# Four fused transformer stages on one core: two interleaved halves, with the first block's probabilities times values on DVE

### What is the reference?

```python
def block(x, c, ...):                       # stages 0, 1 and 3 (here blocks 0, 1 and 2)
    sh1, sc1, g1, sh2, sc2, g2 = split(silu(c) @ ada_w + ada_b, 6)
    x = x + g1 * attention(layernorm(x) * (1 + sc1) + sh1)
    return x + g2 * (gelu(modulated_layernorm(x) @ fc1_w + fc1_b) @ fc2_w + fc2_b)

# block 0: 16 heads of 9; attention over the HEADS of one token
attn = softmax(einsum('nthd,ntkd->nthk', q * 9 ** -0.5, k))
out = einsum('nthk,ntkd->nthd', attn, v).transpose(0, 2, 1, 3).reshape(n, t, d) @ proj_w + proj_b
# block 1: q and k normalised over each head, attention over the 32 tokens, exact gelu
# rotation (stage 2), between blocks 1 and 2:
U, _ = qr(P)                                # P is 144 x 64
R = expm(A)                                 # A: skew 64 x 64 of each sequence, from silu(cond) @ W.T + b
z = x @ U
x = x + (z @ R - z) @ U.T
# block 2: attention over the 32 tokens, gelu by tanh
```

### Which lines change?

The attention of one half of the tiles (4 of 8) runs in one stage with the MLP of another half: block 1's first half with block 0's second, and so on, and the MLP of the last half stands alone at the end; each half of the rotation comes behind a stage. In block 0 the chain's 67 steps all lie in its part, the product of probabilities and values is made on DVE (three steps after the scores) and its sum goes to PSUM, and the second operands of the matrix exponential's sums come from PSUM. The layer normalisation is applied on ACT in place of DVE, from a bias and a scale that POOL makes. The diff, cut to its core (the first loop over `st` is PE's, the second DVE's; the list with `scores` is PE's, the one with `spread` and `gelu` ACT's; `multiply_qk` is the query-key product that stays on POOL):

```diff
...
-CH_START, CH_QKV, CH_MOD, CH_GATES = 3, 1, 3, 1
-CH_SUM, CH_EXPM, CH_TAIL, CH_L1 = 2, 2, 0, 0
-
-ISD_STEP = 1 + (PAIR_STEPS + 1 - CH_START - 4 * CH_QKV - CH_MOD - CH_SUM - CH_GATES) // (CH_SUM + CH_EXPM)
-assert ISD_STEP <= T
+CH_START = 3
+
+
+CH_L0 = ((2, 1, 2), (2, 1, 2), (2, 1, 2), (2, 2, 3), (2, 1, 2), (2, 1, 2), (2, 1, 2),
+         (1, 1, 2), (1, 1, 2), (1, 1, 2), (1, 1, 1), (0, 0, 1))
 EXPM = 5 + SQUARINGS
-EXPM_AT = [()] + [(0, 1)] + [(e,) for e in range(2, EXPM)]
+EXPM_FIRST = {3: 0, 4: 2, 5: 4, 6: 6, 7: 8}
+EXPM_SECOND = {3: 1, 4: 3, 5: 5, 6: 7, 7: 9}
...
+            for st in range(L0_END):
+                ch = CH_L0[st]
+                if st in EXPM_FIRST:
+                    expm(EXPM_FIRST[st], ch[0])
+                else:
+                    chain(ch[0])
+                if 0 <= st - 4 < T - 1:
+                    o_transpose(0, st - 4)
+                if st < T:
+                    sum_products(st, ch[1])
+                else:
+                    chain(ch[1])
+                if 0 <= st - 4 < T - 1:
+                    project(0, st - 4)
+                if st == 0:
+                    generators(0)
+                if st == 1:
+                    generators(1)
                     modulation(2)
                     gates_by_sequence(2)
-
+                if st == T:
+                    ln2_transpose(0, 0)
+                if st == T + 1:
+                    ln2_transpose(0, 1)
+                    fc1(0, 0, 0)
+                    fc1(0, 0, 1)
+                if st == T + 2:
+                    fc1(0, 0, 2)
+                    fc1(0, 0, 3)
+                    fc1(0, 0, 4)
+                if st == T + 3:
+                    for t in range(HT):
+                        fc2(0, t)
+                if st in EXPM_SECOND:
+                    expm(EXPM_SECOND[st], ch[2])
+                else:
+                    chain(ch[2])
...
+                qk_transpose(0)
+                fc1(m, k, 0)
+                qk_transpose(1)
+                fc1(m, k, 1)
+                scores(0)
+                fc1(m, k, 2)
+                scores(1)
+                probs_transpose(0)
+                fc1(m, k, 3)
+                scores(2)
+                probs_transpose(1)
+                values(0)
+                fc1(m, k, 4)
+                scores(3)
+                probs_transpose(2)
+                values(1)
+                o_transpose(n, t0)
+                fc2(m, u0)
+                probs_transpose(3)
+                project(n, t0)
+                values(2)
+                fc2(m, u0 + 1)
+                o_transpose(n, t0 + 1)
+                values(3)
+                project(n, t0 + 1)
+                fc2(m, u0 + 2)
+                o_transpose(n, t0 + 2)
+                fc2(m, u0 + 3)
+                project(n, t0 + 2)
+                o_transpose(n, t0 + 3)
+                project(n, t0 + 3)
+                if m == 1:
+                    rotate(k)
+
+            def next_norms(n1, h1, n2, h2):
+
+                ln2_transpose(n2, 2 * h2)
+                ln1_transpose(n1, 2 * h1)
+                ln1_transpose(n1, 2 * h1 + 1)
+                project_qkv(n1, HT * h1)
+                project_qkv(n1, HT * h1 + 1)
+                ln2_transpose(n2, 2 * h2 + 1)
+                project_qkv(n1, HT * h1 + 2)
+                project_qkv(n1, HT * h1 + 3)
+
+            attention_and_mlp(1, 0, 0, 1)
+            next_norms(1, 1, 1, 0)
+            attention_and_mlp(1, 1, 1, 0)
+            next_norms(2, 0, 1, 1)
+            attention_and_mlp(2, 0, 1, 1)
+            next_norms(2, 1, 2, 0)
+            attention_and_mlp(2, 1, 2, 0)
...
+            def skew():
+
+                v.wait_ge(ex_v, 1)
+                v.tensor_tensor(pair_banks(), pair_banks(),
+                                sgn[:].unsqueeze(1).to_broadcast([P, PAIRS, R]), ALU.mult).then_inc(a_ps, 1)
+                v.wait_ge(a_ready, 1)
+                for buf, c, i in ((pol, cf[7], 0), (EF[:, 0], cf[4], 1), (low, 1.0, 2)):
+                    ins = v.scalar_tensor_tensor(out=buf, in0=pair_banks(), scalar=c, in1=eye(i),
+                                                 op0=ALU.mult, op1=ALU.add)
+                ins.then_inc(ex_dve, 1)
...
-            def ln_apply(i, h):
-                v.wait_ge(rstd_ready, 2 * i + h + 1)
-                if i >= 1:
-                    v.wait_ge(xnT_ps, 2 * i + h - 1)
-                for t in range(HT * h, HT * h + HT):
-                    ins = v.tensor_scalar(xn[:, t, :], x[:, t, :], mv[:, t, 0:1], rstd[:, t:t + 1],
-                                          ALU.subtract, ALU.mult)
-                ins.then_inc(xn_ready, 1)
...
+            def weigh_heads(t):
+
+                prod = prod_pv[t % 2].rearrange("p (h d k) -> p h d k", h=HEADS, d=DH)
+                acc = ps[:, Y, 0:D].rearrange("p (h d) -> p h d", h=HEADS)
+                pr = probs4[:, t % 4, :].rearrange("p (h k) -> p h k", h=HEADS)
+                values = qkv[:, t, 2 * D:].rearrange("p (k d) -> p d k", k=HEADS)
+                v.tensor_tensor(prod, pr.unsqueeze(2).to_broadcast([P, HEADS, DH, HEADS]),
+                                values.unsqueeze(1).to_broadcast([P, HEADS, DH, HEADS]), ALU.mult).then_inc(pv_prod, 1)
+                v.wait_ge(pv_prod, t + 1)
+                link(v.tensor_reduce(acc, prod, AX.X, ALU.add))
+                if t >= 2:
+                    v.wait_ge(o_stored, 16 * B * (t - 1))
+                v.tensor_tensor(o_heads[:, t % 2].rearrange("p (h d) -> p h d", h=HEADS), acc,
+                                rinv[:, t % 4, :].unsqueeze(2).to_broadcast([P, HEADS, DH]),
+                                ALU.mult).then_inc(heads_out, 1)
+
...
+            for st in range(L0_END):
+                ch = CH_L0[st]
+                chain(ch[0])
+                if st in EXPM_FIRST:
+                    expm(EXPM_FIRST[st])
+                if 1 <= st <= T:
+                    sum_probs(st - 1)
+                if st == T - 1:
+                    ln2_stats(0, 0)
+                chain(ch[1])
+                if st < T:
+                    shift_scores(0, st)
+                if 0 <= st - 4 < T - 1:
+                    gate1(0, st - 4)
+                if st == T:
+                    ln2_stats(0, 1)
+                if 0 <= st - 3 < T:
+                    weigh_heads(st - 3)
+                if st == 1:
                     modulation(2)
-                    chain(1)
-
+                if st == 2:
+                    skew()
+                if st == T:
+                    ln2_modulate(0, 0)
+                if st == T + 1:
+                    ln2_modulate(0, 1)
+                if st == T + 3:
+                    ln2_stats(0, 2)
+                    for t in range(HT):
+                        gate2(0, t)
+                chain(ch[2])
+                if st in EXPM_SECOND:
+                    expm(EXPM_SECOND[st])
...
-                def weigh_heads(t):
-
-                    prod = prod_pv[t % 2].rearrange("p (h d k) -> p h d k", h=HEADS, d=DH)
-                    if t >= 2:
-                        v.wait_ge(o_stored, 16 * B * (t - 1))
-                    v.wait_ge(pv_prod, t + 1)
-                    dst = o_heads[:, t % 2].rearrange("p (h d) -> p h d", h=HEADS)
-                    for i in range(2):
-                        hs = slice(HC * i, HC * i + HC)
-                        link(v.tensor_reduce(dst[:, hs], prod[:, hs], AX.X, ALU.add))
-                        chain(share(CH_EXPM, i, 2))
-                    v.tensor_tensor(dst, dst, rinv[:, t % 2, :].unsqueeze(2).to_broadcast([P, HEADS, DH]),
-                                    ALU.mult).then_inc(heads_out, 1)
...
+            def apply(g, done):
+                for t in (2 * g, 2 * g + 1):
+                    ins = a.activation(xn[:, t, :], x[:, t, :], ACT.Identity, bias=nbias[:, t:t + 1], scale=rstd[:, t:t + 1])
+                ins.then_inc(done, 1)
...
+                spread(0)
+                gelu(m, k, 0)
+                spread(1)
+                gelu(m, k, 1)
+                exponential(n, t0)
+                gelu(m, k, 2)
+                exponential(n, t0 + 1)
+                probs_out(0)
+                gelu(m, k, 3)
+                exponential(n, t0 + 2)
+                probs_out(1)
+                gelu(m, k, 4)
+                exponential(n, t0 + 3)
+                probs_out(2)
+                o_out(n, t0)
+                probs_out(3)
+                o_out(n, t0 + 1)
+                o_out(n, t0 + 2)
+                o_out(n, t0 + 3)
...
-                    def weigh_values(t):
-
-                        g.wait_ge(exp_done, t + 1)
-                        if t >= 2:
-                            g.wait_ge(heads_out, t - 1)
-                        pr = probs[:, t % 2, 0:HEADS * HEADS].rearrange("p (h k) -> p h k", h=HEADS)
-                        values = qkv[:, t, 2 * D:].rearrange("p (k d) -> p d k", k=HEADS)
```

(147 more changed lines are left out.)

1309 lines of the change are left out of this document (609 added, 700 removed).

### What does the profiler show before the change?

The page is one execution under the profiler, slowest core; times in us unless marked ns, Lnnn a source line. Parts: engine busy times, 40 slices in busy tenths (PEclk is TensorE's granted clock), DMA queues, the critical chain, the costliest instruction groups (busy, mean ns, idle before and its releaser), DMA issues.

```text
span 517.9 us, 8372 instructions
## 1 busy us (share of the span) xinstructions
PE 377.2 (73%) x3153; PEld 254.4 (49%) x3153; DVE 339.2 (65%) x1134; ACT 118.8 (23%) x198; POOL 167.5 (32%) x167
## 2 busy tenths in 40 slices
PE   3599963563748687646989786586799757887797
PEld 3345642452636566532358543354338533455337
DVE  6635189989989988656577857875753353665311
ACT  1021100200002022121200036863120304763130
POOL 3200754843829756105002237012002014052103
PEclk9997596967869887757985586699999958998699
DMA  9945760001001010200000300000000000000001
GB/s 234 191 103 124 149 135 2 6 7 11 8 7 13 6 13 9 19 6 2 1 0 2 85 0 1 0 3 1 1 1 1 0 0 2 1 4 1 0 1 46
DMA packets 28152, 15.50 MB, mean 30 GB/s; under 512 B 21856, under 2 KB 26544, under 8 KB 28032
## 3 DMA queue, kind: packets, MB, share of 16 engines
q1 hardware_dynamic: 28112, 14.97, 14.0%
HBM read 13.15 MB, written 1.81 MB: 29 GB/s over the span
## 4 chain that ended last, share of the span: by engine, by line
DVE 44%; PE 40%; issue 7%; ACT 4%; DMA 2%; POOL 2%; SPq 0%; DVEq 0%; POOLq 0%; ACTq 0%
PE ps L289 9%; PE ps L290 7%; PE ps L659 6%; PE ps L301 4%; PE ps L432 3%; DVE kexp L986 3%; DVE fcol L725 3%; PE ps L552 2%; DVE xn L850 2%; PE ps L523 2%; DVE ps L713 2%; DVE fcol L710 2%; DVE rowmax L953 2%; DVE piv L709 2%; DVE RD L743 2%
## 5 line engine op out<-in xcount | busy, mean ns | idle before, releaser
L1276 POOL TENSOR_TENSOR x<-x,delta 128x144 f32<-128x144 f32 x48 | 23.7, 495 | 154.8 <-DVE delta L1008 95.6
L301 PE MATMUL ps<-W,const 64*64 64x66 f32 x128 | 17.2, 268 | 48.7 <-DVE W L728 47.3
L289 PE MATMUL ps<-xmT,w 128*128 128x512 f32 (+1 forms) x60 | 35.5, 676 | 8.3 <-DVE xmT L865 8.3
L301 PEld LDWEIGHTS ps<-W,const 64*64 64x64 f32 x128 | 12.4, 166 | 59.3 <-DVE W L728 54.9
L659 PE MATMUL ps<-w,hT 128*128 128x144 f32 (+1 forms) x240 | 41.1, 339 | 0.0
L1206 ACT ACTIVATE probs<-probs 128x512 f32<-128x512 f32 (+1 forms) x24 | 13.5, 561 | 110.2 <-DVE probs L957 100.0
L659 PEld LDWEIGHTS ps<-w,hT 128*128 128x128 f32 (+1 forms) x240 | 38.0, 231 | 1.3 <-issue 0.8
L1339 POOL COPY vexp<-qkv 32x144 f32<-32x144 f32 x64 | 24.1, 377 | 44.2 <-ACT qkv L1157 40.5
L432 PE MATMUL ps<-const,xn 128*72 128x128 f32 x96 | 19.5, 372 | 23.2 <-DVE xn L850 19.5
L1315 POOL TENSOR_TENSOR kexp<-qkv 128x2304 f32<-128x2304 f32 x4 | 22.5, 5632 | 36.8 <-PE ps L365 36.8
L1157 ACT COPY qkv<-ps 128x432 f32<-128x432 f32 x24 | 12.2, 517 | 96.6 <-PE ps L290 96.6
(11 more groups left out here) (168 smaller groups left out, 898.9 us busy)
## 6 DMA issues: line engine op xcount, KB each, us to landing
gates<-gate_scratch SPq DMA_DIRECT2D x12, 288.0 KB, 5.6
kexp<-rot_w_dram SPq DMA_DIRECT2D x1, 2560.0 KB, 19.2
w<-fc_w_dram SPq DMA_DIRECT2D x6, 360.0 KB, 21.0
hT<-ada_w_dram SPq DMA_DIRECT2D x3, 540.0 KB, 7.0
wq<-qkv_w_dram SPq DMA_DIRECT2D x3, 270.0 KB, 4.5
x<-x_in_dram SPq DMA_DIRECT2D x1, 576.0 KB, 3.7
o_scratch<-kexp SPq DMA_DIRECT2D x32, 18.0 KB
o<-o_scratch SPq DMA_DIRECT2D x8, 72.0 KB, 1.9
```

The lines of the kernel that those rows point to most:

```text
L289: pe.matmul(dst, lhs(0, k0), rhs(0, k0), start=True, stop=False)
L301: mm = pe.matmul(ps[0:R, 7, ROW2 * i:ROW2 * i + stop - k], ident[0:R, k + i:k + i + 1].to_broadcast([R, R]), src[:, k:stop], start=True, s ...
L1276: g.tensor_tensor(x[:, t, :], x[:, t, :], delta[:, t % 4, :], ALU.add).then_inc(done, 1)
```

### What were the times without the change?

| | before |
|---|---|
| measured time, median of 3 runs | 519.64 us |
| profiled execution, its own time | 519.76 us |
| its span in the trace | 517.9 us |
| PE busy | 377.2 us (73%) |
| PE weight loads busy | 254.4 us (49%) |
| DVE busy | 339.2 us (65%) |
| ACT busy | 118.8 us (23%) |
| POOL busy | 167.5 us (32%) |
| shares of the chain that ended last | DVE 44%, PE 40%, issue 7%, ACT 4% |

### What did the forecast say?

DVE was taken to bound the kernel up to about 300 us, PE behind that; first part 22 + 12 - 20 - 8 - 5 + 13 - 20 = -6, then -13: 519.6 - 6 - 13 = 501 us, range 476 to 526.

### What happened to the run time?

The kernel now needs 16.5% more time.

The changed kernel takes 605.62 us (median of 4 runs, 602.81 to 610.22) beside 520.34 us for the kernel before, measured with it: a ratio of 1.1648 (95% interval 1.157 to 1.1727), so 85 us slower.

A forecast was written before the change was run, and what follows sets the result against it.

The forecast's parts named there:

- My strongest way to the slow side: Products and exposed factorisation steps stretch the first block 20 us more, table loads delay every exponential: about 530 us; slower 0.25.
- the 33 us that I had put at it: First block, DVE savings: about 20 us by operands through PSUM, 8 on copies and small multiplies, 5 by normalisation on ACT.
- the denser order costs perhaps 13 us: First block: all 67 factorisation steps back to back, each waiting 0.86 us for PE, add perhaps 13 us.
- The product was sized at 2.7 us: First block: eight products of probabilities and values moved from POOL to DVE add about 8 x 2.7 = 22 us.
- The wait of the product behind POOL: First block: the first three DVE products stand behind a running POOL product, perhaps 4 us each, 12 us more.
- Half of the first MLP, some 20 us, is hidden: Half of the first MLP runs under the first block or the next block, saving some 20 us.
- 25 us of PE's idle time: Behind the first block, one half's MLP fills the other's attention, winning back 25 of about 62 us idle on PE.
- these norms: Behind the first block: norms between stages still stand alone, a reason for only 25 us back; no size of their own.
- the table loads: Alternating exponentials and GELUs need eight loads a stage at 1.28 us, 41 us in four stages, perhaps 12 showing.
- the sums with an operand in PSUM: First block: DVE operations beside POOL products fall from 6.4 to 1.2 us through PSUM, saving about 20 us.

### Why was the prediction wrong?

I forecast 501 us (476 to 526) and "faster"; the measured time is 605.62 us beside 520.34. My strongest way to the slow side, 530 us, was of the right kind and far too small.

**The main cause: work was put on the busiest engine of the first block.** Until the last head of the first block comes back from memory, the kernel after takes 306.8 us and the kernel before 223.2 us; behind that point they take 297.0 and 294.7 us. In the first part DVE has 42.5 us more work, and with it 41.1 us more idle time, 31.1 us of it waiting for PE's broadcasts, since DVE and PE wait for each other by turns in the steps of the factorisation. Two things were added: eight products of 4.28 us (34.2 us) and, by the step lists of both kernels, 61 of the 67 steps of the factorisation ahead of the last head (10 + 3 x 5 + 7 + 3 x 5 + 3 x 4 + 2) in place of 43 (10 + 3 + 7 x 4 + 2): 18 more, at the 2.36 us that one of them holds DVE, are some 42 us. The granted clock of this part fell too, from 0.81 to 0.73, but the products that both kernels make in it (score sums, exponential, the first 128 broadcasts) kept PE busy only 6.4 us longer. By difference some 34 us of other work went, near the 33 us that I had put at it (20 for sums through PSUM, 8 for copies and small multiplies, 5 for the normalisation).

- With the product of probabilities and values put back on POOL alone the kernel took 579.51 us, 26 us less.
- With 16 steps of the factorisation left out alone it took 585.13 us (one run), 20 us less, 13 of them ahead of the last head.
- With both, and the product's sum ahead of the middle step of the factorisation in each round, it took 533.92 us, 72 us less, and the load of the last head was issued at 236.0 us, with 61 us less work for DVE ahead of it.
- Three edits that only moved work about inside the block gave nothing: the exponential spread over more steps 615.28 us, the product one step earlier 609.77 us, the product where DVE waits for PE's score sums 606.31 us.

So what DVE is given in this block counts, and of the orders tried none helped.

**The step that failed first: "all 67 steps now stand in this block ... the denser order costs perhaps 13 us".** I priced the waits of the added steps and not the steps. They had stood under the first MLP, where DVE had room, as the kernel before shows (start and end, length, then busy us of PE, PE's weight loads, DVE, ACT and POOL, and the granted clock):

```profile
208.00:306.00 98.00, 75.44 (x402) 50.29 (x400) 64.60 (x318) 13.08 (x20) 16.22 (x25) 0.70 0.07 15
```

DVE is busy 64.60 of these 98 us. Ahead of the last head a step holds it 2.36 us, some 42 us for the 18, for which the sum had no term. The waits were too small as well: the 13 us came to 31.1 (60.8 us of waiting for broadcasts in place of 29.7).

**The product was sized at 2.7 us and took 4.28.** I doubled an operation on 1152 elements that took 1.36 us and read its operand in a row (a subtraction, which I took for a multiply). Here the values are 36 bytes apart; with the values read in a row a multiply of as many elements took 2.55 us and the kernel 592.19 us (one run), 13 us less. The Trainium skill states a rule that fits, in "SBUF — State Buffer", under "Door 1: The DMA port swizzle": accesses in a row are at full speed within a 16-byte line, so four f32 can be strided over for free, and each step to a new line costs. By that rule each value here costs; the runs agree, with 4.28 against 2.55 us.

**The wait of the product behind POOL, 12 us in my sum, came the other way round.** All eight products took 4.25 to 4.33 us; no product of POOL was running when one of them began. It was POOL that stood: an add that takes it 0.49 us elsewhere took 4.45 us, to 0.35 us behind the end of DVE's product of 145.3 to 149.6 us, and the next query-key product started behind it. POOL's timeline after (start us, us, operation, idle before):

```profile
145.46 4.45 POOL L1442 TENSOR_TENSOR x<-x,delta 128x144 f32<-128x144 f32 x1 [5.43 <-DVE delta L986]
149.87 5.35 POOL L1459 TENSOR_TENSOR vexp<-qkv 128x2304 f32<-128x2304 f32 x1
...
222.93 0.49 POOL L1442 TENSOR_TENSOR x<-x,delta 128x144 f32<-128x144 f32 x1
```

**"Half of the first MLP, some 20 us, is hidden" and the 25 us of PE's idle time that I expected back from the overlap came to nothing in sum.** Behind the last head PE has 24 us less to do than before and the time is the same. That taking turns works is shown by its removal: with the MLP whole and then the attention in each stage the kernel took 641.47 us, 36 us more. Most of that went with the lower clock: behind the last head the same products kept PE busy 237.8 us at 0.75 in place of 205.8 us at 0.83. But cutting the blocks into halves puts more norms between stages, where PE stands still. The first stage of attention and MLP and the stretch of norms and projections behind it, in the kernel after (the same columns):

```profile
351.50:381.00 29.50, 25.46 (x272) 14.17 (x272) 12.79 (x27) 24.77 (x33) 1.00 (x3) 0.91 0.01 1
381.00:414.00 33.00, 16.81 (x92) 10.12 (x79) 17.07 (x38) 9.59 (x19) 14.15 (x38) 0.80 0.10 26
```

In the stage PE is busy 25.46 of 29.5 us, in the stretch behind it 16.81 of 33. PE's waits behind the last head (line, who ended the wait, us in all, times, longest), before:

```profile
PE ps L432 <- DVE xn L850: 13.3, 6, 4.8
...
PE ps L539 <- DVE qkv L942: 2.8, 1, 2.8
```

and after, for the same transposes of the layer norm and of the normalised queries and keys:

```profile
PE ps L437 <- ACT xn L1198: 27.2, 15, 4.8
PE ps L660 <- DVE qkv L1036: 20.0, 2, 10.0
```

16 us became 47. I had named these norms in half a sentence and given them no number. That they are the whole of what the overlap lost was not tried by a run. Nor is the first block to blame for it: with its added work taken out (533.92 us) the part behind the last head still took 293.4 us, though 16 steps of the factorisation were missing.

**Right: the table loads.** I expected 41 us of loads in the stages and 12 us of them to show; with GELU left out, and 32 of 38 loads with it, the kernel took 591.19 us (one run), 14 us less. The Trainium skill says in "ScalarE: Activation LUTs", under "What ACT_TABLE_LOAD costs", that a load takes about 1283 ns and that a drain of about 1380 ns comes with it; the trace agrees on the load (1.283 us) and shows no drain of that size, since in the first stage of attention and MLP each load starts 0.01 to 0.03 us behind the activation before it, and the next activation 0.01 to 0.03 us behind the load.

**Right in the outcome: the sums with an operand in PSUM.** The ten operations on 128x1024 elements took 32.6 us before and 12.0 us after. The rows that I compared did not show the reason: the one with an operand in PSUM (1.22 us) ran while POOL stood still, where one with both operands in SBUF took 1.22 us too. The kernel after shows it, where the masking, with an operand in PSUM, takes 1.23 us while POOL's product runs:

```profile
93.11 5.37 POOL L1459 TENSOR_TENSOR vexp<-qkv 128x2304 f32<-128x2304 f32 x1 [15.14 <-PE ps L491]
...
96.42 1.23 DVE L890 TENSOR_TENSOR ps<-ps,const 128x1024 f32<-128x1024 f32 x1 [1.40 <-ACT ps L1220]
```

**What stays open.** How much of the 41 us of added idle time belongs to the products and how much to the steps: taken out alone they gave 26 and 20 us, together with the moved sum 72, and the two without the moved sum were not run together. Those 16 steps were left out altogether, while the kernel before does them behind the last head. Why the granted clock fell ahead of the last head (0.81 to 0.73) was not tried either.

### What carries over to other kernels?

When work is moved into a stage, count it against the engine that bounds that stage, in full, and not only the waits that it makes; what it leaves behind is worth something only if the stage that it left gets shorter. Read the size of an operation from a row with the same access pattern, since a product with one f32 operand strided took 1.7 times as long here as with it in a row. Before you reorder a stage in which two engines hand work to and fro, take a piece of the work out and see whether the time follows: here it did, while three new orders gave nothing.

### What did the runs show that I had not expected?

- A DVE multiply of 128x2304 f32 with one operand 36 bytes apart took 4.28 us, with that operand in a row 2.55 us.
- Sorting the same work into MLP first and attention second lowered the granted clock behind the last head from 0.83 to 0.75 and raised PE's busy time from 205.8 to 237.8 us.
- Beside a DVE product with both operands in SBUF, POOL's add of 0.49 us took 4.45 us, and in the three cases seen (4.45 to 4.51 us) it ended 0.35 us behind the product.
- Where ACT shifted between two functions 35 times, 1.283 us each, only about a third of the time of the 32 loads left out came off the end (14 of 41 us).
